# Twelve constant matrix products per step in the first and last laps of a pipelined attention kernel

## What was changed

In laps 0, 1 and 2 (c0 on, c3 off) and in laps 34 and 35 (f on, c2 off), TensorE multiplies two constant tiles (a 128x128 tile of ones and 256 columns of the bias rows, bf16) six times after the c0 scores of each step and six times after the values product. The results go to the second bank of a slot that no stage uses in that lap, and nothing reads them.

```diff
+                def idle_products(n):
+
+                    if static(i) and on("c0", i) and not on("c3", i):
+                        spare = slot[1][:, 512:512 + S]
+                    elif static(i) and on("f", i) and not on("c2", i):
+                        spare = slot[0][:, 512:512 + S]
+                    else:
+                        return
+                    for _ in range(n):
+                        pe.matmul(spare, ones_bf[:, :], bias_rows[:, 0:S], start=True, stop=True)
+
                 for g in range(STEPS):
                     scores("c3", g)
                     scores("c0", g)
+                    idle_products(6)
                     extra(g)
                     scores("f", g)
                     turn(g)
...
                     select(g, 1)
                     values(g)
+                    idle_products(6)
                     count_sign(1, g)
```

## The computation

```python
scores = jnp.einsum('bhqd,bhkd->bhqk', qn, kn)
temp = jax.nn.sigmoid(x.mean(axis=1) @ Wt + bt) + 0.5
scores = scores / temp[:, None, None, :]
kk = max(1, S // 4)
vals, idx = jax.lax.top_k(scores, kk)
w = jax.nn.softmax(vals, axis=-1)
...
out = out @ Wo + bo
gate = jax.nn.sigmoid(x @ Wg + bg)
return gate * out + (1.0 - gate) * x
```

## Where the time went without the edit

| what | before |
|---|---|
| time, median of 3 (lowest to highest) | 2008.16 us (2008.01 to 2009.22) |
| profiled execution: its time, its span | 2006.86 us, 2004.9 us |
| TensorE busy | 1587.7 us, 79% |
| VectorE busy | 1674.2 us, 84% |
| ScalarE busy | 1525.3 us, 76% |
| GpSimd busy | 1539.3 us, 77% |
| granted TensorE clock, mean | 0.899 |

### One profiled run, no edit

How to read it: one execution, slowest core, us unless ns; L and a number is a source line. 1 busy time by engine, 2 the same in 40 slices (tenths; PEclk the granted TensorE clock), 3 DMA queues, 4 the chain that set the end, 5 groups by cost and what they waited for, 6 DMA issues and landing times. The chain is left out here.

```text
span 2004.9 us, 69822 instructions
## 1 busy us (share of the span) xinstructions
PE 1587.7 (79%) x21949; PEld 1247.7 (62%) x21950; DVE 1674.2 (84%) x3778; ACT 1525.3 (76%) x2198; POOL 1539.3 (77%) x4113
## 2 busy tenths in 40 slices
PE   2367889999999889999999988999999888766322
PEld 1245666777777777777777777777777776654211
DVE  5321799999999999999999999999999998897565
ACT  2355798888898888888889888888898998654310
POOL 5565788888988888888888888888899888785200
PEclk9855999999999999999999999999999999895555
DMA  1211111111111111111111111111111110000010
GB/s 34 80 57 50 56 51 50 52 48 48 53 54 54 54 54 54 54 49 41 53 53 50 49 49 51 50 50 51 46 53 53 53 54 13 9 8 7 13 58 26
DMA packets 87093, 92.18 MB, mean 46 GB/s; under 512 B 7072, under 2 KB 82400, under 8 KB 82400
## 3 DMA queue, kind: packets, MB, share of 16 engines
q1 hardware_dynamic: 85344, 90.02, 13.1%
q10 hardware_dynamic: 1664, 1.05, 0.2%
HBM read 45.95 MB, written 41.16 MB: 43 GB/s over the span
## 5 line engine op out<-in xcount | busy, mean ns | idle before, releaser
L629 PE MATMUL slot<-q_stack,k_stack 128*128 (+1 forms) x5120 | 816.8, 291 | 187.1 <-DVE mask_d L1201 124.1
L857 ACT ACTIVATE mask_a<-slot 128x1024 bf16<-128x1024 f32 x768 | 764.5, 1025 | 110.5 <-PE slot L629 98.9
L629 PEld LDWEIGHTS slot<-q_stack,k_stack 128*128 (+1 forms) x5120 | 486.3, 101 | 408.8 <-issue 169.0
L1152 DVE MAX8 top<-p_sel 128x8 f32<-128x256 f32 x1024 | 387.4, 419 | 40.5 <-issue 35.9
L1201 DVE TENSOR_SCALAR mask_d<-slot 128x1024 bf16<-128x1024 f32 x256 | 311.1, 1215 | 61.3 <-PE slot L629 58.5
L660 PE MATMUL p_sel<-k_stack,q_stack 128*128 (+1 forms) x1024 | 267.2, 284 | 28.8 <-DVE top L1152 25.9
L663 PE MATMUL p_sel<-neg_ident,mask_d 128*128 128x128 bf16 x2048 | 268.8, 227 | 0.0
L640 PE MATMUL p_cnt<-half_bf,mask_a 128*128 128x1 bf16 x6144 | 232.2, 164 | 14.6 <-ACT mask_a L857 13.9
L640 PEld LDWEIGHTS p_cnt<-half_bf,mask_a 128*128 128x128 bf16 x6144 | 216.7, 97 | 27.3 <-ACT mask_a L857 16.0
L663 PEld LDWEIGHTS p_sel<-neg_ident,mask_d 128*128 128x128 bf16 x2048 | 206.7, 101 | 17.1
L680 PE MATMUL slot<-v_parts,p_hi 128*128 (+1 forms) x2048 | 159.5, 178 | 33.4 <-DVE p_lo L1218 18.5
(11 more groups left out here) (254 smaller groups left out, 3279.7 us busy)
## 6 DMA issues: line engine op xcount, KB each, us to landing
k_stack<-parts_scratch SPq DMA_DIRECT2D x32, 576.0 KB
q_stack<-parts_scratch SPq DMA_DIRECT2D x96, 192.0 KB
parts_scratch<-parts SPq DMA_DIRECT2D x64, 192.0 KB, 2.2
value_scratch<-v_parts SPq DMA_DIRECT2D x32, 200.0 KB, 2.1
q_stack<-thrT SPq DMA_DIRECT2D x320, 12.0 KB
x_in<-in_L_attn_x SPq DMA_DIRECT2D x32, 128.0 KB, 2.2
base_scratch<-base_r SPq DMA_DIRECT2D x32, 128.0 KB, 1.8
gate_scratch<-gate_r SPq DMA_DIRECT2D x32, 128.0 KB, 1.7
```

Source lines behind the costliest of these rows:

```text
L629: mm = pe.matmul(slot[SLOT[st]][:, hh * 512 + kt * S:hh * 512 + (kt + 1) * S], operand(k_stack, st, h, kt * P, P), operand(q_stack, st, h, ...
L857: act.activation(mask_a[j][:, :, :, :].rearrange("p a t s -> p (a t s)"), slot[SLOT[C[j]]][:, :], ACT.Sign).then_inc(s_mask[j].sem, 1)
L1152: ins = dve.max(top8[gp // 4][:, qt, hp, :], p_sel[:, qt * S:(qt + 1) * S])
```

## On the chip

The kernel now needs 6.1% more time.

| what | before | after |
|---|---|---|
| time, median (lowest to highest) | 2008.09 us (2004.71 to 2009.22) | 2130.91 us (2126.1 to 2134.34) |
| ratio, 95% interval | | 1.0613 (1.0588 to 1.0638) |
| span of the profiled execution | 2004.9 us | 2130.3 us |
| TensorE busy | 1587.7 us | 1649.7 us |
| VectorE busy | 1674.2 us | 1659.5 us |

The account below looks back on a forecast made before the run. It took laps 0 to 2, 34 and 35 as a relay at a low clock with no engine full; gains of 8, 5, 2, 3 and 0 us made 18, less 3 for clock drops: 1993 us, range 1980 to 2012.

Parts of the forecast that it names:

- The sum: Laps 0 to 2, 34 and 35: gains of 2, 5, 8, 3 and 0 us, 18 us, less 3 us for clock drops.
- A filled TensorE gets the high clock: Laps 0 to 2 and 34: added products fill TensorE, which should raise the granted clock from mostly 0.50 to 0.62.
- The argument from TensorE's busy share: From 200 us, busy 21.3 of 25 us got 0.95; with products, 29 of 40 us, 70%, a share that kept 0.93.
- What the high clock is worth in laps 0 to 2: Gains at the high clock: 8 us in lap 2, 5 us in lap 1, 2 us in lap 0.
- the exchange of scores and signs between TensorE and ScalarE: Laps 0 to 2 run as a relay; in lap 2 ScalarE's signs wait 16.8 of 50 us for TensorE's scores.
- The 11.6 us that the forecast read as one wait for thresholds in lap 0: Lap 0 waits 11.6 us for one DMA of thresholds, so its gain was put at 2 us.
- Lap 34: Two or three relay links of 0.4 us a step, less the products: 3 us gained.
- Behind it, with lap 35: Lap 35, one of the laps given products, was forecast to gain 0 us.
- The way to the slower side that was named: Clock stays mostly low, products spill by about 1 us a step over 40 steps: about 2035 us; slower had chance 0.15.

## Looking back

### Why the prediction was wrong

The prediction was 1993 us, faster with a chance of 0.75; 2130.91 us was measured.

**What it left out, and the main cause.** The sum held only the laps in which products were added, on the assumption that the other laps, whose source stays, keep their time. That step failed. The 576 instructions ahead of the loop (288 products with weight loads) moved its place within the 16 KB packets in which TensorE's code is loaded. The loop of 1658 instructions, which before stayed held once it was loaded, then had to be loaded anew in each lap: 9 packets a lap, 261 in the whole execution for 51. At each jump back TensorE stood still for 4.7 and then 1.4 us, VectorE and ScalarE waited behind it, and the lap grew from 52.8 to 58.5 us. Over 23 jumps that is 132 us, more than the whole loss of 123 us. Two runs show it. The kernel before with nothing but 32 one-column products (64 instructions) during setup took 2139.63 us, 6.7% more. The changed kernel with 96 such products, which make the shift three whole packets (less one instruction), took 2000.23 us, 0.3% less than before.

**A filled TensorE gets the high clock: right.** Between 100 and 200 us, in the first laps, the granted clock was 0.50 to 0.57 before and 0.87 to 0.99 after, and in lap 34 it rose from 0.58 to 1.00. The argument from TensorE's busy share was weaker than its outcome: in 150 to 175 us the kernel before was busy for 19.1 of 25 us at 0.50, the changed one for 18.1 of 25 us at 0.88.

**What the high clock is worth in laps 0 to 2: 15 us forecast, 2 to 5 us found.** This step failed too. The forecast took the exchange of scores and signs between TensorE and ScalarE as what sets these laps. Score products did get faster (mean 404 ns to 300 ns in 75 to 200 us, 13 us less busy), and TensorE's waits for the signs before the count products fell from 11.3 to 2.6 us. But its waits for the new thresholds, which come from GpSimd through a transpose and a DMA, rose from 12.4 us in 4 waits to 17.1 us in 6. The 11.6 us that the forecast read as one wait for thresholds in lap 0 were two, the longest 9.0 us. The six in the changed kernel:

```profile
90.97 1.01 PE L629 MATMUL slot<-q_stack,k_stack 128*128 128x256 bf16 x4 [7.14 <-DMA q_stack<-thrT]
...
106.74 0.60 PE L629 MATMUL slot<-q_stack,k_stack 128*128 128x256 bf16 x4 [1.91 <-DMA q_stack<-thrT]
...
127.62 0.59 PE L629 MATMUL slot<-q_stack,k_stack 128*128 128x256 bf16 x2 [3.81 <-DMA q_stack<-thrT]
...
147.81 0.60 PE L629 MATMUL slot<-q_stack,k_stack 128*128 128x256 bf16 x4 [0.80 <-DMA q_stack<-thrT]
...
171.26 1.01 PE L629 MATMUL slot<-q_stack,k_stack 128*128 128x256 bf16 x4 [3.32 <-DMA q_stack<-thrT]
...
194.38 0.60 PE L629 MATMUL slot<-q_stack,k_stack 128*128 128x256 bf16 x4 [0.15 <-DMA q_stack<-thrT]
```

They come about every half lap: each half lap's scores need thresholds that the half lap before it made, so a faster TensorE arrives early and waits. ScalarE's waits for scores in 75 to 200 us, which the forecast expected to shrink, came to 48.5 us before and 48.9 us after. The added products themselves kept TensorE busy for 42.0 us there and stand in its order ahead of later scores; how much they took back and how much the thresholds did, no run separates. This reading rests on the traces; no run made the threshold path shorter. The size of the gain is not settled either. GpSimd's first step on lap 3's counts came at 216.7 us for 218.9 us before, but over the three kernels without products in these laps it scattered from 215.8 to 218.9 us. The kernel with all products and the loop's place restored was 5.2 us faster in the median than the one with the products in the last laps alone (2000.23 and 2005.4 us).

**Lap 34: 3 us forecast, 6.1 us found (48.9 to 42.8 us). Behind it, with lap 35: nothing forecast, 3.5 us lost (158.8 to 162.3 us).** In lap 34 the exchange between VectorE and TensorE was the limit, as forecast: TensorE's waits for VectorE's masks before scores fell from 9.4 to 5.1 us. In lap 35 the products stand in the way of the next scores. The chain of waits of the changed kernel (start us, us, piece) has them on the path:

```profile
1969.28 0.39 PE slot L680 x16
1969.66 1.32 PE slot L760 x12
1970.99 0.45 PE slot L629 x4
1971.52 1.12 ACT expd L951
```

Together that is 2.6 us gained, too little to be told: the kernel with the last laps' products alone took 0.9995 of the time before (interval 0.9982 to 1.0008). All products together, with the loop's place restored, gave 6.7 us; the two traces of before and after had put the gain of the ends at 4.8 us (2.2 and 6.1 less 3.5).

**The way to the slower side that was named** had the clock staying low and the products spilling over, 2035 us. The clock did not stay low; the slower side came by a way that was not named.

### What to carry to other kernels

Before adding or removing instructions ahead of a long hardware loop, look at the code packets that the profile lists. If the loop runs without any, its place and length are part of the tuning: here 64 instructions ahead of it cost 5.7 us in each of 23 laps. A difference that shows in laps whose source did not change, with TensorE idle for no shown reason at the turn of the lap and code packets arriving in every lap, points to code loading; test it by shifting the loop with a few instructions that do nothing. And where engines pass work around, ask which handoff comes next once the one you speed up is no longer last.

### What the runs showed of the hardware

- A loop of 1658 TensorE instructions ran 23 laps without a code packet at two places (the kernel before, and shifted by three packets less one instruction) and with nine packets a lap at two others (63 and 576 instructions on). Within a packet these are nearly the same two places: the first two lie one instruction apart, and so do the others (63 and 64 on). 1658 instructions are 6.5 packets of 256, so by its place the loop lies in seven or in eight packets. That seven with one loaded ahead are held and eight with one ahead are not would give the nine; it is inferred from the counts, and where exactly the border lies was not tried.
- Once the loop is not held, it is all loaded again, not only the packet that is missing: nine loads a lap for a shift of a quarter of one. The cost sits at the jump back (4.7 and 1.4 us of TensorE's waits, 5.7 us in the lap's length); the later packets of the lap arrive without a long wait of TensorE.
- The loop that waits for its code also has the lower clock: in 351 to 1690 us of after the granted clock is 0.91, in 345.6 to 1571.4 us of before it is 0.97; with the loop shifted by 63 instructions alone it is 0.91, with its place restored 0.97.
